# A decoder layer on one core: the experts' down product regrouped, the cross attention's first queries computed in the self attention phase, and part of the routed sum moved ahead

## The edit

Three things, and an order:

- Experts: the down product of an expert is split by slots into a main part of 128 slots (9 fp32r matmuls of 512 columns) and a rest of 64 slots. The rests of both experts of a pair are done together, once per pair, by 6 plain float32 matmuls of 512 columns on unsplit operands, into the two halves of the partitions of one bank. The raw down weights get two more buffers, high and low parts of the hidden tile shrink from 192 to 128 columns, and y is stored in a main and a rest part. ScalarE's low_part now stands ahead of the copies of the next weights in its order. The low part of the last 96 rows of the down weights moves from VectorE to GpSimd, and VectorE multiplies the last hidden chunk ahead of the remaining low part of the down weights.
- The layernorm, transposes, splits and query projection of the first four sequences of the cross attention, with the loads and splits of Wq, move into the last steps and the tail of the self attention phase; the splits of the cross attention's Wo and of the gate weights move into the first two steps of its loop.
- Shared phase: in turns 1 to 3 the routed sums of token tiles 0 and 1 are made between the hidden chunks instead of after them.

```diff
-CROSS_FIRST = {12: (None, ("ck", 0)), 13: (("ck", 1), ("ck", 2)), 14: (("ck", 3), ("cv", 0)), 15: (("cv", 1), ("cv", 2))}
+CROSS_FIRST = {12: (None, None), 13: (("ck", 0), ("ck", 1)), 14: (("ck", 2), ("ck", 3)), 15: (("cv", 0), ("cv", 1))}
...
         proj += [("v", t + 1)] if t + 1 < BATCH else []
-        proj += [two]
+        proj += [two] if two else []
         proj += [("o", t - 1)] if t else []
         ex[0] += [("x", t + 2 * XQ)] if t + 2 * XQ < BATCH else []
+        if t == BATCH - 1:
+            ex[1] += [("cx", 0)]
+            ex[0] += [("cx", 1)]
         ex[0] += [("pv", t)]
         ex[1] += [("rt", t)]
-    proj += [("cv", 3), ("o", BATCH - 1)]
+    proj += [("cv", 2), ("cv", 3), ("o", BATCH - 1)] + [("cq", i) for i in range(KC)]
+    ex[1] += [("cx", 2)]
+    ex[0] += [("cx", 3)]
     return {u: n for n, u in enumerate(proj)}, [{u: n for n, u in enumerate(e)} for e in ex]
 
 
-def self_phase(nc, x_in, pieces, bqkv, bo, out_x, stage, ident, kept, ctx_in, bk, kv_pieces, next_pieces, early):
+def self_phase(nc, x_in, pieces, bqkv, bo, out_x, stage, ident, kept, ctx_in, bk, bq, ahead_pieces, early):
 
...
+            def turn_cross_x(m):
+                pe.wait_ge(s_cxn, m + 1)
+                transpose4(pe, exchange((m + 1) % 2, ("cx", m)), cx_sb[m], ident[:]).then_inc(s_cxt, 1)
 
...
+                    hi, lo = xT[1]
+                    for b, m in ((1, 2), (0, 3)):
+                        pe.wait_ge(s_er[b], exchanged(b, ("cx", m)))
                 pe.wait_ge(s_cl, XQ)
-                pe.wait_ge(s_kl, KC if kind == "ck" else 2 * KC)
+                pe.wait_ge(s_kl, {"ck": KC, "cv": 2 * KC, "cq": 3 * KC}[kind])
                 cols = slice(i * P, (i + 1) * P)
                 for k in range(KC):
...
+                    if kind == "cq":
+                        ins = matmul3(pe, out, (wv[0][:, k, cols], wv[1][:, k, cols]), (hi[:, k, :], lo[:, k, :]),
+                                      k == 0, k == KC - 1)
+                    elif kind == "ck":
...
                     project_v(t + 1)
                 probs_T(t, 0)
                 probs_T(t, 1)
-                unit(two)
+                if two:
+                    unit(two)
+                if t == BATCH - 1:
+                    turn_cross_x(0)
+                    turn_cross_x(1)
                 probs_T(t, 2)
                 probs_T(t, 3)
                 if t + 2 * XQ < BATCH:
...
                     project_out(t - 1)
                 rinv_T(t)
                 attend_v(t)
+            unit(("cv", 2))
             unit(("cv", 3))
+            turn_cross_x(2)
+            turn_cross_x(3)
             project_out(BATCH - 1)
+            for i in range(KC):
+                unit(("cq", i))
 
 
...
+            for n in range(2 * KC + 2, 3 * KC):
+                kv_hi(n)
             attn_hi(BATCH - 1)
-            unit_out(("cv", 3))
+            for i in range(2, XQ):
+                unit_out(("cv", i))
+            for m in range(2, XQ):
+                cross_x_hi(m)
+            for m in range(2):
+                ctx_hi(XQ + m)
+            act.wait_ge(s_bqs, 1)
+            unit_out(("cq", 0))
+            ctx_hi(XQ + 2)
+            unit_out(("cq", 1))
+            ctx_hi(XQ + 3)
+            unit_out(("cq", 2))
+            unit_out(("cq", 3))
 
         @block.vector
         def _(dve):
...
                 ins.then_inc(s_pos, 1)
 
-            for t in range(XQ):
-                turn_x(t)
-            pe.wait_ge(s_lo, KC)
-            for i in range(KC):
-                unit(("q", 0, i))
...
+                if t == 1:
+                    for n in range(KC, len(pieces)):
+                        split_lo(n)
+                    delta_eps()
                 if 1 <= t <= BATCH:
                     attn_lo(t - 1)
...
                 late = [u for u in (cross_units(t - 1)[2:3] if t else []) if u[0] == "q" and u[2] == 0]
+                if t == 1:
+                    for n in range(KC, len(pieces)):
...
+
+    def last(self):
+        return Pair(self.n - 1, 1 - self.odd, self.uses - 1 + self.odd)
+
+
+def pair(n):
+    return Pair(n, n % 2, n // 2)
+
+
+def two_pairs(i):
+
+    return Pair(2 * i + 1, 1, i), Pair(2 * i + 2, 0, i + 1)
 
 
...
-        raw_d = two(sb, "raw_d", [P, 3, H])
+        raw_d = [two(sb, f"raw_d{p}_", [P, 3, H]) for p in range(2)]
...
-        hid = [two(sb, f"hid_{b}", [P, 3, CAP], F32R) for b in range(2)]
-        y_sb = two(sb, "y", [HALF, 2, H])
+        h_raw = [two(sb, f"h_raw{p}_", [P, 3, CAP]) for p in range(2)]
+        hid = [two(sb, f"hid_{b}", [P, 3, P], F32R) for b in range(2)]
+        y_main = two(sb, "y_main", [P, H])
...
             def load_d(g, b, first):
                 if not first:
-                    sp.wait_ge(s_dl[b], 2 * g)
-                row = (2 * g + b) * M
-                sp.dma_start(raw_d[b][:, 0:2, :], wd_in[bass.ds(row, 2 * P), :].rearrange("(c p) n -> p c n", p=P)
-                             ).then_inc(s_ld[b], 16)
-                sp.dma_start(raw_d[b][0:96, 2, :], wd_in[bass.ds(row + 2 * P, 96), :]).then_inc(s_ld[b], 16)
-
-            def store(g, b):
-                e = 2 * g + b
-                sp.wait_ge(s_y[0], e + 1)
-                sp.wait_ge(s_y[1], e + 1)
-                sp.dma_start(y_out[bass.ds(e * CAP, CAP), :].rearrange("(f p) n -> p f n", p=HALF), y_sb[b][:]
-                             ).then_inc(s_st[b], 16)
+                    sp.wait_ge(s_dr, g.n - 1)
...
+            def store_main(g, b):
+                e = 2 * g.n + b
+                sp.wait_ge(s_ym, e + 1)
+                sp.dma_start(y_out[bass.ds(e * CAP, P), :], y_main[b][:]).then_inc(s_stm[b], 16)
+
+            def store_rest(g):
+                sp.wait_ge(s_yr, g.n + 1)
+                for b in range(2):
+                    sp.dma_start(y_out[bass.ds((2 * g.n + b) * CAP + P, REST), :], y_rest[b * REST:(b + 1) * REST, :]
+                                 ).then_inc(s_str, 16)
 
...
                     if f is not None:
 
-                        pool.wait_ge(s_dn, 2 * (2 * f[0] + b) + 2)
-                    pool.tensor_tensor(hid[b][1][0:n, c, :], h_raw[b][0:n, c, :], hid[b][0][0:n, c, :].bitcast(F32),
-                                       ALU.subtract).then_inc(s_hl, 1)
+                        pool.wait_ge(s_dm, 2 * f[0].n + b + 1)
+                    pool.tensor_tensor(hid[b][1][0:n, c, :], h_raw[g.odd][b][0:n, c, 0:P],
+                                       hid[b][0][0:n, c, :].bitcast(F32), ALU.subtract).then_inc(s_hl, 1)
+                    if c == 1:
+                        down_lo(g, b)
+
+            def down_lo(g, b):
+
+                pool.wait_ge(s_dh[b], 2 * g.n + 2)
+                pool.tensor_tensor(wd[b][1][0:96, 2, :], raw_d[g.odd][b][0:96, 2, :], wd[b][0][0:96, 2, :].bitcast(F32),
+                                   ALU.subtract).then_inc(s_dp[b], 1)
 
             pool.memset(xones[:], 1.0).then_inc(s_ones, 1)
...
             def half(g, b, last):
                 f = before(g, b, 2)
                 if f is not None:
-                    y_half(*f)
+                    main_out(*f)
                 if b == 0:
...
                 more = not (last and b == 1)
+                low_part(g, b, 0)
                 if more:
                     gu_hi(*nxt(g, b), 0)
-                low_part(g, b, 0)
                 silu(g, b, 0)
+                low_part(g, b, 1)
                 if more:
                     gu_hi(*nxt(g, b), 1)
-                low_part(g, b, 1)
                 hidden_hi(g, b, 0)
                 silu(g, b, 1)
+                low_part(g, b, 2)
                 d_hi(g, b, 0)
-                low_part(g, b, 2)
                 hidden_hi(g, b, 1)
                 silu(g, b, 2)
                 d_hi(g, b, 1)
...
+            def d_lo(g, b):
+                dve.wait_ge(s_dh[b], 2 * g.n + 1)
+                dve.tensor_tensor(wd[b][1][:, 0:2, :], raw_d[g.odd][b][:, 0:2, :], wd[b][0][:, 0:2, :].bitcast(F32),
                                   ALU.subtract).then_inc(s_dl[b], 1)
 
...
+            def rest_out(g):
+                dve.wait_ge(s_dr, g.n + 1)
+                if not (isinstance(g.n, int) and g.n == 0):
+                    dve.wait_ge(s_str, 32 * g.n)
+                dve.tensor_copy(y_rest[:], dn_rest[:]).then_inc(s_yr, 1)
+
...
+                    x_lo(g.next(), 0)
                 more = not (last and b == 1)
                 sums(g, b, 0)
                 if more:
...
                 sums(g, b, 2)
-                d_lo(g, b, 0)
                 hidden(g, b, 2)
-                d_lo(g, b, 1)
...
                     ins.then_inc(s_gu, 1)
 
-            def down(g, b):
-                e = 2 * g + b
-                pe.wait_ge(s_dl[b], 2 * (g + 1))
+            def down_main(g, b):
+
+                e = 2 * g.n + b
+                pe.wait_ge(s_dl[b], g.n + 1)
+                pe.wait_ge(s_dp[b], g.n + 1)
                 pe.wait_ge(s_hl, 3 * e + 3)
-                f = before(g, b, 1)
```

(100 more changed lines are left out.)

543 lines of the change are left out of this document (291 added, 252 removed).

## The computation

```python
x = x + self_attention(layernorm(x), Wqkv, bqkv, Wo, bo)
x = x + cross_attention(layernorm(x), ctx_2048, mask, Wq, bq, Wk, bk, Wv, bv, Wo, bo, ...)
x = x + ffn(layernorm(x), ...)

# in ffn; T = 2048 tokens, E = 64, C = 192, M = 352, H = 512
buf = jnp.zeros((E * C, H), x.dtype).at[slot].set(x[tok]).reshape(E, C, H)
g = jnp.einsum('ech,emh->ecm', buf, Wg)
u = jnp.einsum('ech,emh->ecm', buf, Wu)
out = jnp.einsum('ecm,ehm->ech', jax.nn.silu(g) * u, Wd).reshape(E * C, H)
yk = out[slot].reshape(T, K, H)
y = jnp.sum(yk * topk_w[..., None].astype(yk.dtype), axis=1)
shared = jax.nn.silu(x @ Sg.T) * (x @ Su.T) @ Sd.T
return (y + shared).reshape(B, S, H)
```

## Where the time went without the edit

| | |
|---|---|
| time, median of 3 executions | 1736.71 us (1736.16 to 1737.38) |
| the profiled execution | 1740.59 us, its span 1738.9 us, mean granted TensorE clock 0.944 |
| TensorE (PE) | 1541.3 us busy, 89% |
| VectorE (DVE) | 1231.2 us busy, 71% |
| ScalarE (ACT) | 918.8 us busy, 53% |
| GpSimd (POOL) | 669.2 us busy, 38% |

### Its profile

How to read it: one execution, slowest core, us unless ns; L and a number is a source line. 1 busy time by engine, 2 the same in 40 slices (tenths; PEclk the granted TensorE clock), 3 DMA queues, 4 the chain that set the end, 5 groups by cost and what they waited for, 6 DMA issues and landing times. The chain is left out here.

```text
span 1738.9 us, 31076 instructions
## 1 busy us (share of the span) xinstructions
PE 1541.3 (89%) x10519; PEld 1299.3 (75%) x10519; DVE 1231.2 (71%) x2177; ACT 918.8 (53%) x1765; POOL 669.2 (38%) x917
## 2 busy tenths in 40 slices
PE   5999988699988873099999999999999999799896
PEld 3788866578877653088888888888888888577674
DVE  5677664446878888188888888888888887465465
ACT  3566564444544331077777777777777776311200
POOL 1122142322455556434433344334433342343463
PEclk9999998899999975599999999999999999899998
DMA  6012111312221120397777777787777774434563
GB/s 187 2 55 86 62 37 49 122 47 75 84 56 38 46 48 25 125 341 253 247 268 247 263 243 257 261 270 262 239 257 256 260 245 143 142 120 139 177 193 109
DMA packets 110879, 275.47 MB, mean 158 GB/s; under 512 B 18208, under 2 KB 18304, under 8 KB 110800
## 3 DMA queue, kind: packets, MB, share of 16 engines
q1 hardware_dynamic: 90480, 223.44, 38.2%
q0 software_dynamic: 18464, 50.45, 9.4%
q10 hardware_dynamic: 1856, 0.53, 0.1%
HBM read 232.33 MB, written 42.04 MB: 158 GB/s over the span
## 5 line engine op out<-in xcount | busy, mean ns | idle before, releaser
L1928 POOL TENSOR_TENSOR e_hid<-e_h_raw,e_hid 128x192 fp32r<-128x192 f32 (+1 forms) x192 | 177.9, 926 | 410.2 <-ACT e_hid L1984 408.8
L2142 PE MATMUL e_gu<-e_xT_hi_lo,e_wg 128*128 128x384 f32 (+1 forms) x768 | 231.0, 356 | 2.1 <-issue 1.1
L2142 PE MATMUL e_gu<-e_xT_hi_lo,e_wu 128*128 128x384 f32 (+1 forms) x768 | 229.1, 354 | 0.0
L2144 PE MATMUL e_gu<-e_xT_hi_lo,e_wg 128*128 128x192 f32 (+1 forms) x768 | 193.0, 251 | 0.0
L2144 PE MATMUL e_gu<-e_xT_hi_lo,e_wu 128*128 128x192 f32 (+1 forms) x768 | 192.8, 251 | 0.0
L2055 DVE TENSOR_TENSOR e_total<-e_gu,e_low 128x384 f32<-128x384 f32 (+1 forms) x192 | 106.1, 553 | 106.4 <-ACT e_low L1979 106.4
L40 PE MATMUL e_dn<-e_wd,e_hid 128*96 128x512 f32 (+1 forms) x384 | 154.1, 401 | 0.1
L42 PE MATMUL e_dn<-e_wd,e_hid 128*96 128x512 f32 (+1 forms) x384 | 151.4, 394 | 0.0
L41 PE MATMUL e_dn<-e_wd,e_hid 128*96 128x512 f32 (+1 forms) x384 | 150.4, 392 | 0.0
L2142 PEld LDWEIGHTS e_gu<-e_xT_hi_lo,e_wg 128*128 128x128 f32 (+1 forms) x768 | 138.0, 180 | 7.4 <-DVE e_total L2055 1.3
L2144 PEld LDWEIGHTS e_gu<-e_xT_hi_lo,e_wg 128*128 128x128 f32 (+1 forms) x768 | 139.8, 182 | 1.5
(11 more groups left out here) (320 smaller groups left out, 4027.9 us busy)
## 6 DMA issues: line engine op xcount, KB each, us to landing
e_raw_g<-in_L_ffn_Wg_dram SPq DMA_DIRECT2D x64, 704.0 KB, 6.7
e_raw_u<-in_L_ffn_Wu_dram SPq DMA_DIRECT2D x64, 704.0 KB, 8.4
e_raw_d<-in_L_ffn_Wd_dram SPq DMA_DIRECT2D x64, 512.0 KB, 4.3
y_dram<-e_y SPq DMA_DIRECT2D x64, 384.0 KB, 8.1
e_raw_d<-in_L_ffn_Wd_dram SPq DMA_DIRECT2D x64, 192.0 KB, 4.6
a_v<-in_x_dram SPq DMA_DIRECT2D x16, 256.0 KB, 3.4
s_xr<-in_x_dram SPq DMA_DIRECT2D x16, 256.0 KB, 3.9
x_dram<-s_x SPq DMA_DIRECT2D x16, 256.0 KB, 2.1
```

The source lines that it names most:

```text
L1928: pool.tensor_tensor(hid[b][1][0:n, c, :], h_raw[b][0:n, c, :], hid[b][0][0:n, c, :].bitcast(F32), ALU.subtract).then_inc(s_hl, 1)
L2142: pe.matmul(bank[0:n, 0:2 * CAP], w[b][0][:, k, m:m + n], xT[:, :, k, toks], start=k == 0, stop=False)
L2144: ins = pe.matmul(bank[0:n, 0:CAP], w[b][1][:, k, m:m + n], xT[:, 0, k, toks], start=False, stop=k == KC - 1)
```

## Forecast, written ahead of the run

The prediction took TensorE to set the pace among the experts, busy for all 24.50 us of a stretch. Its terms summed to 42 + 11 + 9 = 62 us, so 1736.7 - 62 = 1674.7 us; predicted 1675 us, range 1655 to 1700.

## Measured

Faster: a run takes 4.3% less time than it did.

The time after is 1661.38 us (1659.52 to 1663.25), against 1736.43 us for the kernel before: the ratio is 0.9571, 95% interval 0.9554 to 0.9589, a gain of 75 us.

What follows compares the result with a forecast made beforehand.

Steps and rivals of the forecast that it cites:

- 42 among the experts: Experts: 8.3 - 4.1 - 2.8 = 1.4 us less TensorE time per pair, 45 us for 32 pairs, taken as 42.
- 11 between the attentions: Self to cross attention: of 18.9 us between products some 8 of barrier and start remain, 11 us less.
- 9 in the shared phase: Shared phase: TensorE idles the last 14 us; half the routed sums early take 9 us off the tail.
- new waits: Experts: allowance that lowers the gain over 32 pairs from 45 us to 42.
- The bet that carried the sign: Experts' rests: two 64-column float32 products run abreast, 3.0 us per pair at most, 2.8 likely.
- VectorE would not become the limit: Experts: VectorE loses one 0.7 us copy per pair and a third of the down weights' low parts.
- The way it could have ended slower: Experts' rests: 64-column products not abreast, pair 10.1 us instead of 8.3, total 1775 us; slower by over 0.2%: chance 0.07.
- The rival: Experts' rests not abreast: 12 instructions take twice 3.0 us, 58 us more, 1775 us; slower by over 0.2%: chance 0.07.

## Looking back

### Why the prediction was right

The forecast was 1675 us, a gain of 62 us in three terms: 42 among the experts, 11 between the attentions, 9 in the shared phase. The time is 1661.4 us, a gain of 75 us. The main cause is that TensorE, which sets the pace among the experts, has less to do there: 35.6 us of the gain come with the experts' change alone. The forecast had this cause right, and it missed a second one, worth 16.8 us by itself.

- **The experts' down product: right, and the main cause.** The forecast took 18 fewer matmuls of 512 columns at 0.23 us, and 2.8 us for the float32 rests of a pair, because two would run abreast, and took off 42 us in all. With the expert phase alone changed the kernel took 1702.6 us instead of 1738.2, 35.6 us less, and the traces show the pair period fall from 23.02 to 21.81 us. The rests took 2.73 us; their instructions start in twos, within 9 ns, every 0.43 us. The Trainium skill, "TensorE: Matmul & The Clock Gate", section "The mechanism", says that matmuls on different tiles of the array overlap, with starts about 4 ns apart. The trace agrees on the overlap; the starts of a pair are 7 to 9 ns apart. The forecast was 1.4 us a pair less a little for new waits, and 1.21 came. It is not waits that took the difference, but sizes: the 36 products of a pair took 8.42 us where the forecast had 8.3, and the 18 that remain 4.39 where it had 4.1. The bet that carried the sign was the abreast running: with the same products one expert after the other the rests took 3.64 us and the period was 22.71 us, 0.91 and 0.90 us more.
- **Why TensorE got all of it.** The forecast said that VectorE would not become the limit and spoke of new waits only in passing. It has room, 16.70 us busy in 21.80. But room is not enough: with both old instruction orders of ScalarE and VectorE the kernel took 1679.3 us, and TensorE's loading of weights waited 16.7 us for VectorE's gate sums in 31 places. With ScalarE's old order alone it took 1664.9 us, not to be told from 1661.4, with the period unchanged. So part of the gain stands on the order, and the forecast never weighed it; VectorE's part in it is needed for the loss, though that order alone was not tried.
- **Between the attentions: a second cause missed, and a term whose size came out partly by luck.** The forecast read the 18.9 us between the last product of one phase and the first query product of the next, kept 8 of them, and gave 11. The first cross scores come 31.0 us earlier. Of these, 18.5 have another cause: the kernel before with only the splits of Wk and Wv moved (GpSimd's low parts of Wk to the end of step 11, Wv loaded from step 11 and split in step 13) began its scores 18.5 us earlier, and took 1721.4 us instead of 1738.2. Before, TensorE waited 7.1 us for a low part of Wk and then 6.6 us for exponentials that stood behind ScalarE's wait for Wv, and after the latter its granted clock was 0.83 in 20 us instead of 1.00. What is left for the barrier is 31.0 - 18.5 = 12.5 us, a difference between traces, as the moved queries were not run alone. It is close to the 11, but made otherwise: 2.2 us of the 18.9 are left and not 8, but the transposes that stood among them only moved, and TensorE has a new wait of 3.5 us inside the self attention. Of the 12.5 us only 7.0 are less idle time of TensorE; the other 5.5 are less busy time for the same 2336 matmuls, at a mean granted clock of 0.99 instead of 0.97. The missed step: the change of load and split times of Wk and Wv inside the self attention, which the kernel after has and the list of changes does not name, was not priced, though both waits stood in the trace of before.
- **The shared phase: right about the tail, wrong that nothing else changes.** The forecast gave 9 us off the tail and left the rest of the phase unchanged. With the sums put back behind the hidden chunks the kernel took 1674.1 us, 13 us more. The trace gives 10.1: 7.0 in the tail, less than the 9, and 3.1 in the turns, where the wait of the gate product for the hidden tile is 5.0 us with late sums and 2.6 us with early ones. The two misses nearly cancel.
- **The sum.** In the two profiled executions, 80 us apart where the medians are 75 apart, the three stretches gained 38, 31 and 12 us, and 1.6 us were lost elsewhere; forecast were 42, 11 and 9. The forecast was a little high on the experts and low on the attentions, and the range of 1655 to 1700 us held because of its width, not because every term was right.
- **The way it could have ended slower** was that the two 64-column products do not run abreast, for 1775 us. It was not met. Even one expert after the other, eight of the twelve instructions ran two abreast, and the one run of that kernel took 1701.3 us. The rival was priced too dearly, too: at the 0.43 us that an instruction takes here, twelve in line would be 5.2 us, where the forecast put 6.0. No run had all twelve in line.

### What to carry to other kernels

Read every wait of the engine that sets the pace, not only at the place that the diff names: a moved load or split shows up as a wait that goes away steps later, and the slow clock after a wait belongs to its price (here 14.3 us of waits were worth 18.5). Two narrow matmuls on different halves of the array's columns cost little more than one (here two start every 0.43 us, and one alone takes as long), so a leftover block can be paired across two independent items even at float32's price. When the pacing engine is made faster, look at the order of instructions on the others: a busy share below 1 (VectorE's was 77%) does not show whether its next input is in time.

### What the runs showed of the hardware

- A float32 product appears as two instructions. One of 512 columns follows another on the same tile after 0.43 us at full clock, where an fp32r product of 512 columns takes 0.23 us. The Trainium skill, "FP8 and Floating Point Precision", section "TensorE Precision Notes", says that true FP32 makes 4 passes through the array. The trace comes near that count: two instructions of 0.43 us are 0.86 us, 3.7 times the 0.23 us of one fp32r product.
- With the rests of one expert after the other's in the program, six instructions of 128 rows start ahead of the first of 96 rows at 1018.375 us, though the first expert has only four of them: two of the second expert's matmuls started ahead of earlier ones of the first. The Trainium skill, "TensorE: Matmul & The Clock Gate", section "The mechanism", says that matmuls start and end strictly in the order of the program. The trace disagrees on the starts, and the measurement decides: in strict order only the border pair could run abreast, and twelve instructions at 0.43 us would take at least 4.7 us; measured were 3.64 us; how far ahead a product may be taken was not tried.
- GpSimd needs 2.06 us (mean) for the low part of 96 rows by 512 columns that it took over from VectorE. TensorE shows no wait for these down weights in the experts' steady course; its one wait of 3.2 us for GpSimd, behind the last gate product, is for the hidden low part.
